# Reordering the instruction streams of one layer pass: scores behind the second up step, output projection ahead of up step 4

**Profiler page.** How to read it: one execution, slowest core, us unless ns; L and a number is a source line. 1 busy time by engine, 2 the same in 40 slices (tenths; PEclk the granted TensorE clock), 3 DMA queues, 4 the chain that set the end, 5 groups by cost and what they waited for, 6 DMA issues and landing times. The chain is left out here.

```text
span 3007.5 us, 64876 instructions
## 1 busy us (share of the span) xinstructions
PE 2791.6 (93%) x22803; PEld 2644.6 (88%) x22803; DVE 1923.6 (64%) x3283; ACT 1518.4 (50%) x3989; POOL 1499.7 (50%) x1493
## 2 busy tenths in 40 slices
PE   4999999999999999999999948997999999999996
PEld 3989898898988889898898937997999999999993
DVE  4566666666666666666666625664777777777764
ACT  4455545545455555545555425765545444555440
POOL 4344344443435444354444425552667677777760
PEclk8999999999999999999999969999999999999999
DMA  4001011010100101011010124452666666666799
GB/s 146 19 27 47 24 36 37 26 47 26 47 24 27 47 26 47 26 39 33 26 47 26 36 78 140 136 144 82 223 213 208 204 208 212 208 205 207 253 319 340
DMA packets 276914, 320.70 MB, mean 107 GB/s; under 512 B 17480, under 2 KB 275784, under 8 KB 276680
## 3 DMA queue, kind: packets, MB, share of 16 engines
q1 hardware_dynamic: 267496, 307.17, 32.6%
q10 hardware_dynamic: 9344, 12.59, 1.1%
HBM read 260.97 MB, written 58.72 MB: 106 GB/s over the span
## 5 line engine op out<-in xcount | busy, mean ns | idle before, releaser
L1672 PE MATMUL u_bank<-x_in,x_w 128*128 128x256 f32 x4608 | 574.5, 283 | 5.7 <-DVE x_w L1766 5.7
L1672 PEld LDWEIGHTS u_bank<-x_in,x_w 128*128 128x128 f32 x4608 | 569.6, 192 | 5.8 <-issue 5.8
L1034 POOL TENSOR_TENSOR hT_lo<-h_tmp,hT_hi 128x512 fp32r<-128x512 f32 x192 | 252.0, 1313 | 363.8 <-DVE hT_hi L884 362.5
L1835 POOL TENSOR_TENSOR x_aT<-x_act,x_aT 128x512 fp32r<-128x512 f32 x128 | 299.4, 2339 | 181.7 <-ACT x_aT L1743 181.7
L377 PE MATMUL m_bank<-yT_hi,w_hi 128*128 128x256 f32 x1152 | 340.7, 296 | 28.4 <-ACT h_tmp L687 28.3
L1734 ACT ACTIVATE x_gelu<-u_bank,x_b1T 128x256 f32<-128x256 f32 x256 | 121.3, 474 | 409.5 <-PE u_bank L1672 409.5
L1831 POOL TENSOR_TENSOR x_w<-expert_raw,x_w 128x768 fp32r<-128x768 f32 x128 | 274.2, 2142 | 103.2 <-DVE x_w L1774 103.2
L377 PE MATMUL m_bank<-yT_lo,w_hi 128*128 128x256 f32 x1152 | 322.5, 280 | 0.0
L377 PE MATMUL m_bank<-yT_hi,w_lo 128*128 128x256 f32 x1152 | 322.5, 280 | 0.0
L1766 DVE TENSOR_TENSOR x_w<-expert_raw,x_w 128x1536 fp32r<-128x1536 f32 x128 | 225.7, 1764 | 100.3 <-ACT x_w L1717 100.3
L1684 PE MATMUL o_bank<-x_w,x_aT 128*128 128x384 f32 x1536 | 287.8, 335 | 1.8 <-POOL x_aT L1835 1.8
(11 more groups left out here) (219 smaller groups left out, 6984.0 us busy)
## 6 DMA issues: line engine op xcount, KB each, us to landing
expert_raw<-in_L_ffn_w_dram SPq DMA_DIRECT2D x384, 384.0 KB, 4.7
ws_raw<-in_L_ffn_w_slot_dram SPq DMA_DIRECT2D x32, 576.0 KB, 6.8
x_in<-in_x_dram SPq DMA_DIRECT2D x32, 384.0 KB
x_res<-in_x_dram SPq DMA_DIRECT2D x32, 384.0 KB, 4.0
residual<-f_sb SPq DMA_DIRECT2D x32, 384.0 KB, 2.5
yn<-yn_sb SPq DMA_DIRECT2D x32, 384.0 KB, 2.5
expert_out<-x_o SPq DMA_DIRECT2D x64, 192.0 KB, 2.9
slots2T<-residual SPq DMA_DIRECT2D x8, 1536.0 KB, 11.6
```

The source lines that it names most:

```text
L1034: nc.gpsimd.tensor_tensor(hT[i % 3][1][:], h_tmp[i % 2][:], hT[i % 3][0][:].bitcast(F32), ALU.subtract).then_inc(hl.sem, 1)
L1672: mm = pe.matmul(u_bank[n % BANKS][:, g, :], w1s[i % 2][a][:, c, g, c2 * P:(c2 + 1) * P], xT[e % 2][b][:, c, :], start=c == 0 and j == 0, ...
L1835: nc.gpsimd.tensor_tensor(aTs[i % 2][1][:], aT[i % 2][:], aTs[i % 2][0][:].bitcast(F32), ALU.subtract).then_inc(al.sem, 1)
```

**Timings so far.**

- profiled execution: 3009.66 us, span 3007.5 us
- PE, PEld busy: 2791.6 us (93%), 2644.6 us (88%)
- DVE, ACT, POOL busy: 1923.6 (64%), 1518.4 (50%), 1499.7 us (50%)
- window 200 to 1900 us (layer loop): 1700 us: PE 1583.05, DVE 1074.11, ACT 887.68, POOL 755.02
- granted TensorE clock there: 0.98 of full speed

**Computes.**

```
q, k, v = split_heads(x @ wq + bq), split_heads(x @ wk + bk), split_heads(x @ wv + bv)
attn = softmax(q k^T * dh**-0.5 + attn_bias[:, None])
x = rmsnorm(x + (attn v) @ wo + bo, alpha1, gamma1)
x = rmsnorm(x + silu(x @ w1 + b1) @ w2 + b2, alpha2, gamma2)
...
logits1 = xg . phi            # phi: normalised slots
disp1, comb1 = softmax over the tokens of a group, softmax over the slots
slots = disp1^T xg            # then experts, and comb1 back to tokens
```

**Patch.** Only the order of calls changes. On TensorE the second key projection goes ahead of `up(m, 1)`, the scores go right behind it, `down(m, 0)` goes behind the scores, and `project_out(a, 1)` goes ahead of `up(m, 4)`. On ScalarE `hi_cT(a, 1)` goes ahead of silu 2 and 3. On VectorE the first half of the second graph's scores goes ahead of the first normalisation, and the low part of the second context goes ahead of the high parts of feed-forward steps 2 and 3.

```diff
 # tensor
-                if A: project(a, U_Q, wq_s, 0); project(a, U_Q, wq_s, 1); project(a, U_K, wk_s, 0)
+                if A: project(a, U_Q, wq_s, 0); project(a, U_Q, wq_s, 1); project(a, U_K, wk_s, 0); project(a, U_K, wk_s, 1)
                 if M: up(m, 1)
-                if A: project(a, U_K, wk_s, 1)
                 if first(a): phi_transposed()
-                if M: down(m, 0)
                 if A: scores(a, 0, r); scores(a, 1, r)
-                if M: up(m, 2); down(m, 1)
+                if M: down(m, 0); up(m, 2); down(m, 1)
                 if A: prob_T(a, 0)
...
                 if R: weights_T(r)
-                if M: up(m, 4)
                 if A: project_out(a, 1)
-                if M: down(m, 2); down(m, 3)
+                if M: up(m, 4); down(m, 2); down(m, 3)
 # scalar
                 if R: comb_exp(r); disp_exp(r)
+                if A: hi_cT(a, 1)
                 if M: silu(m, 2); silu(m, 3)
-                if A: hi_cT(a, 1)
 # vector
-                if A: scores(a, 0); norms(a, 0, 0); scores(a, 1, 0); norms(a, 0, 1); scores(a, 1, 1); norms(a, 1, 0)
+                if A: scores(a, 0); scores(a, 1, 0); norms(a, 0, 0); norms(a, 0, 1); scores(a, 1, 1); norms(a, 1, 0)
...
-                if A: residual(a, 0)
-                if M: h_hi(m, 2)
-                if A: lo_T(a, 1, U_CTX, cT[1][0][:], cT[1][1][:], ch, cl)
-                if M: h_hi(m, 3)
+                if A: residual(a, 0); lo_T(a, 1, U_CTX, cT[1][0][:], cT[1][1][:], ch, cl)
+                if M: h_hi(m, 2); h_hi(m, 3)
```

**Predicted.** TensorE was taken to bound the layer loop. Per pass 1.22 us won less 0.7 us slip, about 0.55 us over 31 passes, takes 17 us off 3011.5: 2993 us, 8 in 10 between 2966 and 3008.

**Effect.** The kernel now needs 0.58% less time.

The changed kernel takes 2993.65 us (median of 4 runs, 2992.86 to 2994.79) against 3010.7 us for the kernel before in the same series: ratio 0.9942, 95% interval 0.9925 to 0.9959, faster by 17 us or 0.6%. The profiled execution took 2994.79 us, its span is 2992.8 us.

The account below looks back on a forecast made before the run.

Parts of the forecast that it names:

- The sum: Whole kernel: 31 passes at about 0.55 us each, 17 us off 3011.5, giving 2993 us.
- 1.22 - 0.7: Per pass: 1.22 us won at the transposition, less 0.7 us by which the low part of step 3 slips.
- TensorE's two waits at the transposition: Waits for the second graph's scores to leave their banks (0.35 us) and for normalised probabilities (0.87 us); both should go.
- The table load moves behind the context copy: At silu 2 and 3: copy runs first, the load, hidden until now, follows; silus come about 1.2 us later.
- About 0.5 us of that comes back: Splits of steps 2 and 3 follow each other without the context split between, returning about 0.5 us of the silus' delay.
- GpSimd's chain: Bias, power and shift steps up to step 4's low part, ending 1021.92, down step 4 starting 1022.06: no slack.
- what was saved ahead of up step 4: The 0.4 us per pass that TensorE saves ahead of up step 4, forecast to be waited away at down step 4.
- The slower side: Delayed silus slow GpSimd's chain by more than the 1.22 us won, say 1.6 us: about 3023 us; slower 0.08.
- the rival at 2962 us: Chain has slack or the load stays hidden: 1.6 us per pass go, about 2962 us; no separate chance given.

**Why the time came out as predicted, and two of the steps did not.**

The main cause: the second key projection ahead of up step 1 and the scores ahead of down step 0 take 1.8 us from each pass, and the context copy (ScalarE's high part of the second graph's attention result) ahead of silu 2 and 3 of the feed-forward, with the table load behind it, costs 1.2 us of them. With only the new order of key projection and scores on TensorE and VectorE the kernel took 2955.58 us, 56 us less than before; with only the rest (output projection ahead of up step 4, context copy and context split ahead of the silus and splits of steps 2 and 3) 3048.86 us, 37 us more; with both 2993.65 us, 17 us less.

- **The sum: 2993 us predicted, 2993.65 measured.** A gain of 0.55 us per pass was forecast (its terms, 1.22 - 0.7, make 0.52), and the passes became 0.6 us shorter. That it came out so close is luck: two terms missed in opposite directions by about as much. With the second miss alone, 1.22 won and 1.21 lost, nothing would have been gained; with the first alone, 1.84 - 0.7 = 1.14 us per pass, about 35 us would have gone. Both are estimates from the figures below.
- **TensorE's two waits at the transposition of the first graph's probabilities go: right. Their worth, 1.22 us per pass: too small.** That term was read from the waits as the profile lists them, each counted from the end that the profile gives for the matmul before. From start to start TensorE's way through down step 1 and the transposition fell from 4.84 to 3.00 us, 1.84 us: at the two waits 1.59 us, as each costs the overlap of matmuls too, and 0.25 us right behind them, where no wait was listed and the cause stays open.
- **The table load moves behind the context copy and delays silu 2 and 3 by 1.2 us: right.** From the context matmuls' end to the first silu it took 0.64 us before and 1.85 after. With a one-column silu ahead of the copy, which puts the load where ScalarE stood idle, the wait at down step 4 went and the kernel took 2969.98 us, 24 us less than with the change as it is.
- **About 0.5 us of that comes back, as VectorE's casts of steps 2 and 3 follow each other without the context split between them: this step failed.** It took the context split for what held up the cast of step 3. Without the split the cast did start 0.76 us earlier behind that of step 2, but it took 1.25 us in place of 0.52: before as after it ended about 0.28 us behind GpSimd's low part of step 2, which ran beside it. From the first cast to GpSimd's next low part it is 2.17 and 2.16 us, so the chain slipped by the full 1.2 us and not by 0.7. With that cast on ScalarE the low parts ran without a gap, the wait at down step 4 fell from 1.50 to 1.09 us and the kernel took 2980.01 us.
- **GpSimd's chain, from the low part of feed-forward step 3 over bias, power and shift steps to the low part of step 4, has no slack, and down step 4 waits away what was saved ahead of up step 4: right.** From the transposition of the routing weights, the last one ahead of the output projection, to down step 2 TensorE saves 0.36 us (5.15 us before, 4.79 after; forecast 0.4), and then stands 1.50 us at down step 4, where before it came 0.14 us after the low part was ready.
- **The slower side did not come**: it wanted the silus late by more than the new order of the scores wins; they were late by 1.2 us against 1.84, though against the forecast 1.22 that would have been a draw. Neither did the rival at 2962 us, of a hidden load or slack in the chain. The new order of key projection and scores alone, at 2955.58 us, shows what was there to win without the rest.

In the changed kernel the load starts right behind the copy, at 997.99, and ends where the silu starts. The Trainium skill, "ScalarE: Activation LUTs", section "Step-by-step: what each stage is for", has the compiler place it right before the ACTIVATE that needs it; the trace agrees. Before the change the load starts 0.02 us behind the end of the last exp's row (1007.95), takes 1.28 us, and the silu starts 0.01 us behind it. The Trainium skill, same page, section "What ACT_TABLE_LOAD costs", gives about 1283 ns and a drain of about 1380 ns on top; the load agrees, and no such drain shows. The measurement decides; a switch cost 1.3 us here.

**What to carry to other kernels.**

A call moved ahead on one engine's stream pushes back everything behind it there. Here that took in a table load, which stood at the first function that needed it: call the new table by a tiny instruction where the engine is idle, as this kernel already does for exp (24 us here, though the kernel still took 14 us more than with the new order of key projection and scores alone). A wait that is removed at one place is only worth what the chain to the next meeting point leaves, so measure the two ways between meeting points (here from the context to down step 4 and back). Try the halves of a change alone: one of them may lose, and the fastest order of this series, that one at 2955.58 us, is one half. That half with the cast of step 3 on ScalarE was not run. Price a wait on TensorE by the starts of the steps around it, not by the idle time in brackets.

**What the runs showed of the hardware.**

VectorE's cast of 128x512 took 0.43 us with GpSimd idle and 1.25 us when it began 0.97 us ahead of the end of a GpSimd operation; it ended 0.28 us behind that operation. A cast of the same size on ScalarE, beside the same operation, took 0.62 us. The context split on VectorE, which reads one operand from PSUM, was not held: 0.56 us beside GpSimd's low part in the kernel before (1011.23, within 1010.64 to 1011.94) and 0.56 us with GpSimd idle after. A second place fits this: with the new order of the key projection, two operations on `xn` (128x384) began 0.23 us into a GpSimd low part (977.33, within 977.10 to 978.39) and took 2.00 us together, where before they ran with GpSimd idle (from 988.78) and took 1.14. That cost no time that shows: the kernel with only the new order of key projection and scores has the 2.00 us too and is the fastest.

The Trainium skill, "SBUF — State Buffer", section "SBUF: two separate sides", describes a port pair that VectorE and GpSimd share as an exclusive lock, held for the whole instruction, which VectorE needs for a two-port mode or two SBUF inputs; the end at 1002.23 behind GpSimd's at 1001.95 agrees with that, and so does the run with the cast on ScalarE. What the runs show is the delay; that it is a lock rests on that page.
